# Moving five input differences from GpSimd to VectorE in a one-core audio tower kernel

## The chip, the cores and the metric

The kernel runs on one core of a Trainium2 chip. The metric is the time of one execution in microseconds (us), taken as the median of three runs. Time within a profile is counted from the first instruction of the span. The engines are TensorE (PE; its weight loads are PEld), VectorE (DVE), ScalarE (ACT), GpSimd (POOL) and SyncE (SP), which here issues nearly all DMAs.

## The reference

Sixteen sequences of 375 steps with 256 features go through three stages in float32: a context projection over the steps 0, 3 and 6 behind each output step, a gated linear recurrence behind a layer norm, and a feed-forward network with binarised weights behind a second layer norm.

```
h = concat(x[t], x[t+3], x[t+6]) @ W.T + b                 # 369 steps remain
h = h + attn(layernorm(h));  h = h + ffn(layernorm(h))

attn: gate, u = split(z @ Wi.T);  u = causal_conv4(u) + conv_b
      forget, inp = split(u @ Wg.T + bg)
      alpha = exp(-8 softplus(base) sigmoid(forget)); beta = sqrt(1 - alpha^2 + 1e-6)
      s[t] = alpha[t] s[t-1] + beta[t] sigmoid(inp[t]) u[t]
      return (gelu(gate) * s) @ Wo.T
ffn:  gelu(z @ binarize(w1).T + b1) @ binarize(w2).T + b2
```

## The kernel before

Each engine has its own instruction stream, written out by hand, with semaphores between them. A loop `body(i, p)` runs over i = 0 to 15; p is the parity of i. One turn of it carries work of several sequences at once: the recurrence of sequence i, the projection, norm and convolution of sequence i+1, the feed-forward network of sequence i-1, and the input terms of a later sequence. The turns 2 to 13 are alike; 0, 1, 14 and 15 differ in places. Nothing is scheduled by a tool: an engine's order is the order of the calls in its `body`, and an engine waits wherever the next instruction's semaphore has not come.

Products are made in single precision from two parts: ScalarE writes a rounded high part (`..._h`), another engine the rest as a low part (`..._l`), and TensorE adds three products (two for the binarised weights). `split_product` (L1188) issues all of them.

**The input terms.** From sequence 3 on, the projection is made from five combinations of shifted inputs, the tile `v` (5 terms of 2 x 123 elements). Three steps make them: `x_differences` (five subtractions of two slices of `x_raw`, on GpSimd, L381 to L385), `x_combine` (three fused multiply-adds on VectorE, L853, L855 and L858, of which the first waits for all five differences), and the split: `terms_high` on ScalarE (L528, writes `v_h`) and `terms_low` on GpSimd (L390, writes `v_l`). TensorE reads both in `A`, a turn later. `x_split` counts the low parts, and a load of a later input waits for it on SP.

**VectorE's turn**, in order: the projection's outputs and the first norm of i+1 (`tok_outputs`, `moments`, `norm` L909), `x_combine(i + 2)`, the recurrence's input product (`input_term` L955), its scaling (L968), the scans (`recur` L975) with the low part `xa_l` (L915) between them, the product with the gate (`gated` L981), the low part of the gated state (`y_low` L986, named u_l in the trace because it reuses that tile), the low parts of the feed-forward activations (`ffn_low` L996, a large half of 2214 elements and a small one of 738), the convolution's taps (`conv` L930) around the small half, the low part of its result (`u_low` L950, three instructions), then the attention sum (L1003), the second norm and the scaling of the feed-forward output.

**ScalarE's turn** behind the gate: the high part of the gated state (L661), that of the large half (L648), the gelu of the gate (L578) and the first tap (L570), the high part of the small half (L648), `terms_high` (L528), the high parts of the convolution (L586). Then it waits for TensorE's forget gates and runs tanh (L597), the exponentials, and tanh again for the input gates, which the input product L955 needs.

**GpSimd's turn**: two small reciprocal roots for the first norm (L404), `terms_low(i + 2)` (L390), `x_differences(i + 3)`, the reciprocal root of the second norm, three sums (L419) and one more (L448).

**TensorE's turn** behind the input product: `B` (the convolution's input, needs xa_l), `D` (the output projection, whose first tile needs y_low), `F` (the feed-forward output, whose second half needs the small half of `ffn_low`), `C_forget` of the next turn (in nine groups of three matmuls: the first three groups, for output block 0, wait for one of the three `u_low` instructions each), then `A`, transposes, `C_input`, `E`.

Of the kernel before, what the change touches and what calls it, by code (L numbers as in the profile page):

```python
# [27 lines left out]
ALU = mybir.AluOpType  # L28
# [89 lines left out]
def at(i, k):  # L118

    return isinstance(i, int) and i == k  # L120


def tower(nc, xT, wtokT, wiT, wgT, woT, w1T, w2T, params, rows, out):
    with ExitStack() as ctx:
        def sb(name, shape, dt=F32):
            return ctx.enter_context(nc.sbuf_tensor(name, shape, dt))

        def sem(name):
            return ctx.enter_context(nc.semaphore(name))
# [23 lines left out]
        x_raw = sb("x_raw", [P, 2, KX, T_IN])  # L153
        v = sb("v", [P, 5, KX, TT])
# [42 lines left out]
        in_x = [sem("in_x0"), sem("in_x1")]  # L197
# [15 lines left out]
        x_hi, x_split = sem("x_hi"), sem("x_split")  # L213
        x_diff, x_terms = sem("x_diff"), sem("x_terms")
# [45 lines left out]
        def delays(a, d):  # L260

            at0 = X_AT[d % NR] + NR * (d // NR)
            return a[:, :, at0:at0 + TT]
# [39 lines left out]
        def exists(i):  # L303

            return not isinstance(i, int) or 0 <= i < NSEQ
# [52 lines left out]
        def _(pool):  # L358
# [11 lines left out]
            def split_x(n, p):  # L370

                pool.wait_ge(x_hi, n + 1)
                hi, lo = (x1_h, x1_l) if at(n, 1) else (x_h[:, :, :], x_l[:, :, :])
                pool.tensor_tensor(lo, x_raw[:, p], raw(hi), ALU.subtract).then_inc(x_split, 1)

            def x_differences(n, p):

                pool.wait_ge(in_x[p], 8 * (n - p) + 16)
                pool.wait_ge(x_split, n)
                x = x_raw[:, p]  # L380
                pool.tensor_tensor(v[:, 1], delays(x, 3), delays(x, 1), ALU.subtract).then_inc(x_diff, 1)  # L381
                pool.tensor_tensor(v[:, 2], delays(x, 4), delays(x, 2), ALU.subtract).then_inc(x_diff, 1)
                pool.tensor_tensor(v[:, 0], delays(x, 2), delays(x, 0), ALU.subtract).then_inc(x_diff, 1)
                pool.tensor_tensor(v[:, 3], delays(x, 2), delays(x, 1), ALU.subtract).then_inc(x_diff, 1)
                pool.tensor_tensor(v[:, 4], delays(x, 3), delays(x, 2), ALU.subtract).then_inc(x_diff, 1)  # L385

            def terms_low(n):

                pool.wait_ge(x_hi, n + 1)
                pool.tensor_tensor(v_l[:, :, :, :].rearrange("p j k t -> p (j k t)"),  # L390
                                   v[:, :, :, :].rearrange("p j k t -> p (j k t)"),
                                   raw(v_h[:, :, :, :]).rearrange("p j k t -> p (j k t)"),
                                   ALU.subtract).then_inc(x_split, 1)

            def tok_sums():

                pool.wait_ge(alpha_sum, 2)
                pool.tensor_tensor(tok_r, raw(flat_gh[:, 0:NJ * DIM]), raw(flat_gl[:, 0:NJ * DIM]),
                                   ALU.add).then_inc(tok_whole, 1)

            def rsqrt(n, which, tiles=slice(0, NT)):

                pool.wait_ge(veps_ready[which], norm_step(n, which, tiles))
                pool.tensor_tensor(rstd[which][0:TT, tiles], var_eps[which][0:TT, tiles], mhalf[0:TT, tiles],  # L404
                                   ALU.pow).then_inc(rstd_ready[which], 1)

            def residual(n, p):

                if at(n, 0):
                    pool.wait_ge(h2_ready, NT)  # L410
                else:
                    rsqrt(n, 1)
                    pool.wait_ge(xn2_ready, 3 * n + NT)
                if at(n, 1):
                    pool.wait_ge(gw_lo, 3)
                if not at(n, 0) and not at(n, 1):
                    pool.wait_ge(out_stored[p], 8 * (n - p))
                for t in range(NT):
                    ins = pool.tensor_tensor(outb[0:TT, p, t], h[0:TT, n % NH, t], row[0:TT, 1], ALU.add)  # L419
                ins.then_inc(outb_ready, 1)  # L420
                if at(n, 0):
                    rsqrt(0, 1)

            def body(i, p):
                if at(i, 1):
                    residual(0, 0)
                    tok_sums()
                if exists(i + 1) and not at(i, 0):
                    rsqrt(i + 1, 0, slice(0, 2))
                    rsqrt(i + 1, 0, slice(2, NT))  # L430
                if at(i, 0):
                    split_x(2, p)
                if at(i, 1):
                    x_differences(3, 1)
                if not at(i, 0) and exists(i + 2):
                    terms_low(i + 2)
                if not at(i, 0) and exists(i + 3):
                    x_differences(i + 3, 1 - p)
                if not at(i, 0):
                    residual(i, p)  # L440
                if exists(i - 1):
                    finish(i - 1, 1 - p)

            def finish(n, p):

                pool.wait_ge(outb_ready, n + 1)
                pool.wait_ge(ffn_scaled, n + 1)
                pool.tensor_tensor(outb[0:TT, p], outb[0:TT, p], ffn_s[0:TT], ALU.add).then_inc(out_ready, 1)  # L448
# [38 lines left out]
            fold_w2()  # L487
            pool.wait_ge(in_row, 16)
            steps(body)


# [263 lines left out]
        def _(dve):  # L755
# [62 lines left out]
            def tok_outputs(n, stage):  # L818
# [24 lines left out]
                else:  # L843
# [2 lines left out]
                    out(8, 2, dve.scalar_tensor_tensor(out=hn[:, 2], in0=m3, scalar=4.0, in1=hn[:, 2],  # L846
                                                       op0=ALU.mult, op1=ALU.add))

            def x_combine(n, p):

                k = n - DIRECT
                dve.wait_ge(x_diff, 5 * k + 5)
                dve.scalar_tensor_tensor(out=v[:, 0:3:2], in0=v[:, 0:2], scalar=-2.0, in1=v[:, 1:3],  # L853
                                         op0=ALU.mult, op1=ALU.add).then_inc(x_terms, 1)
                dve.scalar_tensor_tensor(out=v[:, 3], in0=v[:, 3], scalar=-2.0, in1=v[:, 4],  # L855
                                         op0=ALU.mult, op1=ALU.add).then_inc(x_terms, 1)
                dve.wait_ge(x_terms, 3 * k + 2)
                dve.scalar_tensor_tensor(out=v[:, 4], in0=delays(x_raw[:, p], 1), scalar=-2.0, in1=v[:, 4],  # L858
                                         op0=ALU.mult, op1=ALU.add).then_inc(x_terms, 1)
# [252 lines left out]
            def body(i, p):  # L1112
                if at(i, 0):
                    return first(i, p)
                if at(i, NSEQ - 1):
                    return last(i, p)
                if at(i, 1):
                    input_term(i)
                    add_tok(2, 0, (0,))
                    add_att(0, 0)  # L1120
                    add_tok(2, 0, (1,))
                    norm(0, 0, 1, xn, xn2_ready, t2_done)
                    moments(2, 0, slice(0, 2))
                    add_tok(2, 0, (2,))
                    xb_low(0)
                else:
                    tok_outputs(i + 1, 0)
                    moments(i + 1, 0, slice(0, 2))
                    tok_outputs(i + 1, 1)
                    xb_low(i - 1)  # L1130
                moments(i + 1, 0, slice(2, NT))
                norm(i + 1, 1 - p, 0, xn, xn1_ready, t1_done, slice(0, 2))
                norm(i + 1, 1 - p, 0, xn, xn1_ready, t1_done, slice(2, NT))
                if not at(i, 1):
                    if exists(i + 2):
                        x_combine(i + 2, p)
                    input_term(i)
                scale_input(i, 0, 2)
                scale_input(i, 2, 3)
                recur(i, range(0, 1))  # L1140
                xa_low(i + 1, BANK_T1)
                recur(i, range(1, KH))
                gated(i, p)
                if at(i, 1):
                    x_combine(3, 1)
                y_low(i)
                ffn_low(i - 1, 0)
                conv(i + 1, (1,))
                ffn_low(i - 1, 1)
                conv(i + 1, (2, 3))  # L1150
                u_low(i + 1)
                if at(i, 1):
                    mix_weights()
                    mixed_low()
                add_att(i, p)
                norm(i, p, 1, xn, xn2_ready, t2_done)
                scale_ffn(i - 1)

            steps(body)
            n = NSEQ - 1  # L1160
            p = n % 2
# [405 lines left out]
```

## Time and profile before

| | us |
|---|---|
| median of 3 runs | 640.26 (640.24 to 640.54) |
| the profiled execution | 642.84 |
| its span, first to last instruction | 641.0 |

| engine | busy us | share of the span | instructions |
|---|---|---|---|
| PE | 599.2 | 93% | 3976 |
| DVE | 545.3 | 85% | 1184 |
| ACT | 438.8 | 68% | 646 |
| POOL | 215.3 | 34% | 213 |

The profiled execution is 2.58 us longer than the median of the runs, and 1.84 us of it lie outside the span. Busy times overlap, and matmuls are pipelined, so a busy PE is not a PE at its peak. An idle stretch carries the name of what released it.

### The profile page before, as it was taken

Reading aid. Unit: us, or ns where it says so; the run is one execution under the profiler, and the core shown is the slowest. Engines: PE = TensorE matmul, PEld = TensorE weight load, DVE = VectorE, ACT = ScalarE, POOL = GpSimd, SP = SyncE. Lnnn points to the kernel's source line nnn. Section 1 sums busy time; section 2 is a strip of 40 time slices with the busy share of each in tenths; the row PEclk is TensorE's granted clock in tenths of the full one; section 3 lists DMA queues with packets and bytes.
Section 4 is the critical chain, followed back from the end, with each engine's and each line's share of the span. In section 5 each row is a group of like instructions: output and inputs, shape, how many; then the busy total and the mean of one; then the engine's idle time right before and its main releaser. Section 6 shows DMA issues by size and latency. Waiting matters only on the chain.

```text
span 641.0 us, 10539 instructions
## 1 busy us (share of the span) xinstructions
PE 599.2 (93%) x3976; PEld 575.4 (90%) x3976; DVE 545.3 (85%) x1184; ACT 438.8 (68%) x646; POOL 215.3 (34%) x213
## 2 busy tenths in 40 slices
PE   9998698999999999999999999999999999999895
PEld 8897697989999899999989999999989999999785
DVE  5875889889899988889889888989988898988764
ACT  5687674866858596685859578585958768685842
POOL 4313434316061432507043350704334070410230
PEclk9999889999999999999999999999999999999988
DMA  8300000101001010100101010010101000000001
GB/s 321 121 1 25 0 1 1 48 2 30 21 1 48 1 49 2 34 15 2 48 2 49 1 36 13 3 48 1 49 0 42 8 6 20 1 24 1 25 1 47
DMA packets 5918, 18.38 MB, mean 29 GB/s; under 512 B 582, under 2 KB 951, under 8 KB 5484
## 3 DMA queue, kind: packets, MB, share of 16 engines
q1 hardware_dynamic: 5580, 17.43, 8.3%
q8 instruction: 31, 0.51, 0.3%
q10 hardware_dynamic: 288, 0.28, 0.1%
q14 instruction: 19, 0.16, 0.1%
HBM read 11.67 MB, written 6.05 MB: 28 GB/s over the span
## 4 chain that ended last, share of the span: by engine, by line
DVE 37%; issue 20%; POOL 18%; ACT 16%; PE 7%; DMA 1%; ACTq 0%; DVEq 0%; POOLq 0%; SPq 0%
PE ps L1188 7%; POOL v_l L390 6%; ACT g_h L648 5%; DVE state L975 4%; POOL rstd L404 4%; ACT uc L570 4%; DVE xn L909 3%; DVE state L968 3%; DVE state L981 3%; DVE stats L829 3%; DVE state L955 2%; ACT v_h L528 2%; DVE xa_l L915 2%; DVE sums L1014 2%; DVE xb_l L961 2%
## 5 line engine op out<-in xcount | busy, mean ns | idle before, releaser
L390 POOL TENSOR_TENSOR v_l<-v,v_h 128x1230 fp32r<-128x1230 f32 x13 | 38.0, 2924 | 221.4 <-ACT v_h L528 221.4
L1188 PE MATMUL ps<-u_h,wg_h 128*128 128x370 f32 x288 | 101.1, 351 | 7.3 <-DVE u_l L950 5.7
L1188 PE MATMUL ps<-u_l,wg_h 128*128 128x370 f32 x288 | 95.6, 332 | 0.0
L1188 PE MATMUL ps<-u_h,wg_l 128*128 128x370 f32 x288 | 95.4, 331 | 0.0
L1188 PE MATMUL ps<-xb_h,w_sign 128*128 128x370 f32 x256 | 88.2, 345 | 2.9 <-DVE xb_l L961 2.8
L1188 PE MATMUL ps<-w_sign,g_l 128*123 128x256 f32 x384 | 89.3, 281 | 0.0
L1188 PE MATMUL ps<-w_sign,g_h 128*123 128x256 f32 x384 | 89.2, 281 | 0.0
L1188 PE MATMUL ps<-xb_l,w_sign 128*128 128x370 f32 x256 | 86.5, 338 | 0.0
L930 DVE SCALAR_TENSOR_TENSOR uc<-ps,par,uc 128x368 f32<-128x368 f32 (+2 forms) x144 | 77.0, 593 | 2.0 <-ACT uc L570 1.6
L404 POOL TENSOR_TENSOR rstd<-var_eps,mhalf 123x3 f32<-123x3 f32 (+2 forms) x46 | 35.9, 780 | 124.3 <-DVE var_eps L901 124.3
L639 ACT ACTIVATE g<-ps,par,alpha 128x369 f32<-128x369 f32 x128 | 75.2, 695 | 2.4 <-PE ps L1188 2.4
L1188 PE MATMUL ps<-xa_h,wi_h 128*128 128x370 f32 x192 | 65.1, 339 | 10.1 <-DVE xa_l L915 9.9
L597 ACT ACTIVATE decay<-ps,half_bg 128x369 f32<-128x369 f32 x48 | 26.7, 571 | 63.8 <-PE ps L1188 63.8
L1188 PEld LDWEIGHTS ps<-u_h,wg_h 128*128 128x128 f32 x288 | 54.1, 188 | 17.8 <-DVE u_l L950 16.8
L1188 PEld LDWEIGHTS ps<-w_sign,g_l 128*123 128x123 f32 x384 | 69.2, 184 | 0.1
L1188 PEld LDWEIGHTS ps<-w_sign,g_h 128*123 128x123 f32 x384 | 69.1, 184 | 0.0
L1188 PE MATMUL ps<-xa_l,wi_h 128*128 128x370 f32 x192 | 63.7, 332 | 0.0
L1188 PE MATMUL ps<-xa_h,wi_l 128*128 128x370 f32 x192 | 63.7, 332 | 0.0
L996 DVE TENSOR_TENSOR g_l<-g,g_h 128x738 fp32r<-128x738 f32 (+1 forms) x36 | 54.7, 1523 | 9.7 <-ACT g_h L648 9.5
L1188 PEld LDWEIGHTS ps<-u_l,wg_h 128*128 128x128 f32 x288 | 54.4, 189 | 0.0
L1188 PEld LDWEIGHTS ps<-u_h,wg_l 128*128 128x128 f32 x288 | 54.3, 188 | 0.0
L1188 PEld LDWEIGHTS ps<-xb_h,w_sign 128*128 128x128 f32 x256 | 49.7, 194 | 4.2 <-issue 2.9
(174 smaller groups left out, 1649.7 us busy)
## 6 DMA issues: line engine op xcount, KB each, us to landing
x_raw<-xT SPq DMA_DIRECT2D x16, 375.0 KB, 8.9
out<-sums SPq DMA_DIRECT2D x15, 369.0 KB
g<-wgT SPq DMA_DIRECT2D x1, 1152.0 KB, 10.6
sums<-w1T SPq DMA_DIRECT2D x1, 1024.0 KB, 6.2
g<-w2T SPq DMA_DIRECT2D x1, 1024.0 KB, 5.1
sums<-wtokT SPq DMA_DIRECT2D x2, 384.0 KB, 6.4
uc<-wiT SPq DMA_DIRECT2D x1, 768.0 KB, 8.5
beta<-woT SPq DMA_DIRECT2D x1, 384.0 KB, 7.8
```

Source lines behind the costliest of these rows:

```text
L390: pool.tensor_tensor(v_l[:, :, :, :].rearrange("p j k t -> p (j k t)"), v[:, :, :, :].rearrange("p j k t -> p (j k t)"), raw(v_h[:, :, :, ...
L404: pool.tensor_tensor(rstd[which][0:TT, tiles], var_eps[which][0:TT, tiles], mhalf[0:TT, tiles], ALU.pow).then_inc(rstd_ready[which], 1)
L570: act.activation(uc[:, n % 2, c], ps[:, BANK_U[c], 0:T], ACT.Identity, scale=par[:, S_CONVW + TAPS * c + 3:S_CONVW + TAPS * c + 4], bias=p ...
L597: act.activation(dst, ps[:, fg_banks(n)[m], 0:T], ACT.Tanh, scale=0.5, bias=half_bg[:, m:m + 1]).then_inc(tanh_ready, 1)
L639: act.activation(g[:, c], ps[:, e_banks(n)[c], 0:T], ACT.Gelu, scale=alpha1[:, c:c + 1], bias=par[:, S_B1 + c:S_B1 + c + 1]).then_inc(g_re ...
L648: act.activation(g_h[:, a:b], g[:, a:b], ACT.Copy).then_inc(g_hi, 1)
L829: dve.bn_stats(stats[0][0:TT, t], hn[:, t]).then_inc(bn_ready[0], 1)
L909: dve.tensor_scalar(xn[0:TT, t], h[0:TT, n % NH, t], mean[which][0:TT, t:t + 1], rstd[which][0:TT, t:t + 1], ALU.subtract, ALU.mult).then_ ...
L930: dve.scalar_tensor_tensor(out=uc[:, n % 2, c, d:T], in0=ps[:, BANK_U[c], 0:T - d], scalar=par[:, w:w + 1], in1=uc[:, n % 2, c, d:T], op0= ...
L975: dve.tensor_tensor_scan(state[:, c], decay[:, n % 2, c], state[:, c], 0.0, ALU.mult, ALU.add).then_inc(scanned, 1)
L996: dve.tensor_tensor(g_l[:, a:b], g[:, a:b], raw(g_h[:, a:b]), ALU.subtract).then_inc(g_lo, 1)
L1188: ins = pe.matmul(acc, a, b, start=(first and k == 0), stop=(last and k == len(pairs) - 1))
```

## The change

`x_differences` moves from GpSimd's stream to VectorE's, and `x_combine` moves with it, from ahead of the input product to behind the product with the gate. VectorE now makes the differences of sequence i+2 in the turn in which it combines them; before, GpSimd made those of sequence i+3 one turn ahead. GpSimd keeps `terms_low`. In turn 1 the combination stood behind the gate already, and now the five differences stand ahead of it. No matmul, no DMA and no ScalarE instruction is added, removed or moved in its own stream.

```diff
@@ GpSimd
-            def x_differences(n, p):
-
-                pool.wait_ge(in_x[p], 8 * (n - p) + 16)
-                pool.wait_ge(x_split, n)
-                x = x_raw[:, p]
-                pool.tensor_tensor(v[:, 1], delays(x, 3), delays(x, 1), ALU.subtract).then_inc(x_diff, 1)
...
-                pool.tensor_tensor(v[:, 4], delays(x, 3), delays(x, 2), ALU.subtract).then_inc(x_diff, 1)
@@ GpSimd, body
-                if at(i, 1):
-                    x_differences(3, 1)
                 if not at(i, 0) and exists(i + 2):
                     terms_low(i + 2)
-                if not at(i, 0) and exists(i + 3):
-                    x_differences(i + 3, 1 - p)
@@ VectorE
+            def x_differences(n, p):
+
+                dve.wait_ge(in_x[p], 8 * (n - p) + 16)
+                dve.wait_ge(x_split, n)
+                x = x_raw[:, p]
+                dve.tensor_tensor(v[:, 1], delays(x, 3), delays(x, 1), ALU.subtract).then_inc(x_diff, 1)
...
+                dve.tensor_tensor(v[:, 4], delays(x, 3), delays(x, 2), ALU.subtract).then_inc(x_diff, 1)
@@ VectorE, body
                 if not at(i, 1):
-                    if exists(i + 2):
-                        x_combine(i + 2, p)
                     input_term(i)
...
                 gated(i, p)
-                if at(i, 1):
-                    x_combine(3, 1)
+                if exists(i + 2):
+                    x_differences(i + 2, p)
+                    x_combine(i + 2, p)
                 y_low(i)
```

VectorE, one like turn before, from the combination to the first low part of the feed-forward network (`xa_l`, `u_l` and `g_l` are low parts; `ps` is PSUM).

```order
L853 SCALAR_TENSOR_TENSOR v<-v 128x2x246
L855 SCALAR_TENSOR_TENSOR v<-v 128x246
L858 SCALAR_TENSOR_TENSOR v<-x_raw,v 128x246
L955 SCALAR_TENSOR_TENSOR state<-state,uc 128x1107
L968 TENSOR_TENSOR state<-state,beta 128x738
L968 TENSOR_TENSOR state<-state,beta 128x369
L975 SCALAR_TENSOR_TENSOR state<-decay,state 128x369
L915 TENSOR_TENSOR xa_l<-ps,xa_h 128x369 x2
L975 SCALAR_TENSOR_TENSOR state<-decay,state 128x369 x2
L981 TENSOR_TENSOR state<-state,gate 128x1107
L986 TENSOR_TENSOR u_l<-state,u_h 128x1107
L996 TENSOR_TENSOR g_l<-g,g_h 128x2214
```

The three instructions of the combination (L853, L855, L858) leave this place.

VectorE's stream now, from the product with the gate on (its line numbers are those of the changed kernel: L977 is the product with the gate, L982 `y_low`, L992 `ffn_low`, L926 the taps).

```order
L977 TENSOR_TENSOR state<-state,gate 128x1107
L839 TENSOR_TENSOR v<-x_raw 128x246
L840 TENSOR_TENSOR v<-x_raw 128x246
L841 TENSOR_TENSOR v<-x_raw 128x246
L842 TENSOR_TENSOR v<-x_raw 128x246
L843 TENSOR_TENSOR v<-x_raw 128x246
L849 SCALAR_TENSOR_TENSOR v<-v 128x2x246
L851 SCALAR_TENSOR_TENSOR v<-v 128x246
L854 SCALAR_TENSOR_TENSOR v<-x_raw,v 128x246
L982 TENSOR_TENSOR u_l<-state,u_h 128x1107
L992 TENSOR_TENSOR g_l<-g,g_h 128x2214
L926 SCALAR_TENSOR_TENSOR uc<-ps,par,uc 128x368 x3
```

Eight instructions now stand between the product with the gate and `y_low`, and the input product follows the norm directly.

GpSimd, one like turn before, with the low part of the terms and the five differences behind it.

```order
L390 TENSOR_TENSOR v_l<-v,v_h 128x1230
L381 TENSOR_TENSOR v<-x_raw 128x246
L382 TENSOR_TENSOR v<-x_raw 128x246
L383 TENSOR_TENSOR v<-x_raw 128x246
L384 TENSOR_TENSOR v<-x_raw 128x246
L385 TENSOR_TENSOR v<-x_raw 128x246
L404 TENSOR_TENSOR rstd<-var_eps,mhalf 123x3
```

The five differences (L381 to L385) leave this place. GpSimd now (L379 is the low part of the terms, L393 the reciprocal root, L408 and L433 the sums).

```order
L379 TENSOR_TENSOR v_l<-v,v_h 128x1230
L393 TENSOR_TENSOR rstd<-var_eps,mhalf 123x3
L408 TENSOR_TENSOR sums<-h,row 123x256 x3
L433 TENSOR_TENSOR sums<-sums 123x768
L393 TENSOR_TENSOR rstd<-var_eps,mhalf 123x2
```

Behind the low part of the terms comes the second norm's root at once.

## Rows read from the trace of the kernel before

**Rows 1.** The page: its span and the chain that ended last, by engine.

```profile
span 641.0 us, 10539 instructions
...
DVE 37%; issue 20%; POOL 18%; ACT 16%; PE 7%; DMA 1%; ACTq 0%; DVEq 0%; POOLq 0%; SPq 0%
```

**Rows 2.** Timeline, VectorE, turn 8: start us, us, engine, line, operation, count [idle before].

```profile
346.67 0.67 DVE L853 SCALAR_TENSOR_TENSOR v<-v 128x492 f32<-128x492 f32 x1
...
347.69 0.42 DVE L858 SCALAR_TENSOR_TENSOR v<-x_raw,v 128x246 f32<-128x246 f32 x1
348.02 1.30 DVE L955 SCALAR_TENSOR_TENSOR state<-state,uc 128x1107 f32<-128x1107 f32 x1
...
354.27 1.31 DVE L981 TENSOR_TENSOR state<-state,gate 128x1107 f32<-128x1107 f32 x1
357.07 1.40 DVE L986 TENSOR_TENSOR u_l<-state,u_h 128x1107 fp32r<-128x1107 f32 x1 [1.49 <-ACT u_h L661]
359.01 2.47 DVE L996 TENSOR_TENSOR g_l<-g,g_h 128x2214 fp32r<-128x2214 f32 x1 [0.54 <-ACT g_h L648]
...
362.92 0.92 DVE L996 TENSOR_TENSOR g_l<-g,g_h 128x738 fp32r<-128x738 f32 x1
363.76 3.13 DVE L930 SCALAR_TENSOR_TENSOR uc<-ps,par,uc 128x367 f32<-128x367 f32 x6
366.81 2.97 DVE L950 TENSOR_TENSOR u_l<-uc,u_h 128x369 fp32r<-128x369 f32 x3
```

**Rows 3.** Timeline, ScalarE, turn 8: the terms' high part, and the next turn's first tanh.

```profile
362.29 1.27 ACT L528 ACTIVATE v_h<-v 128x1230 fp32r<-128x1230 f32 x1
...
370.64 0.57 ACT L597 ACTIVATE decay<-ps,half_bg 128x369 f32<-128x369 f32 x1 [3.20 <-PE ps L1188]
```

**Rows 4.** Timeline, GpSimd, turn 8: low part, one of five differences, the second norm's root.

```profile
363.63 2.93 POOL L390 TENSOR_TENSOR v_l<-v,v_h 128x1230 fp32r<-128x1230 f32 x1 [17.32 <-ACT v_h L528]
...
367.38 1.02 POOL L382 TENSOR_TENSOR v<-x_raw 128x246 f32<-128x246 f32 x1
...
372.65 0.86 POOL L404 TENSOR_TENSOR rstd<-var_eps,mhalf 123x3 f32<-123x3 f32 x1 [1.82 <-DVE var_eps L901]
```

**Rows 5.** Source L909 (durations: ns min/median/max), then timeline of GpSimd and VectorE, turn 1.

```profile
L909 DVE TENSOR_SCALAR xn<-h,mean,rstd x96: 401/410/3504, 18.6 to 619.4; 123x256 f32<-123x256 f32 x96
...
72.47 3.42 POOL L398 TENSOR_TENSOR sums<-g_h,g_l 128x1536 f32<-128x1536 f32 x1
...
72.53 3.50 DVE L909 TENSOR_SCALAR xn<-h,mean,rstd 123x256 f32<-123x256 f32 x1 [0.17 <-POOL rstd L404]
```

**Rows 6.** Timeline, VectorE and ScalarE, end of turn 13 and turn 14.

```profile
551.81 1.44 DVE L950 TENSOR_TENSOR u_l<-uc,u_h 128x369 fp32r<-128x369 f32 x3
...
568.12 1.31 DVE L955 SCALAR_TENSOR_TENSOR state<-state,uc 128x1107 f32<-128x1107 f32 x1 [0.88 <-ACT state L597]
574.38 1.31 DVE L981 TENSOR_TENSOR state<-state,gate 128x1107 f32<-128x1107 f32 x1
...
554.31 0.57 ACT L597 ACTIVATE decay<-ps,half_bg 128x369 f32<-128x369 f32 x1 [1.87 <-PE ps L1188]
```

**Rows 7.** Timeline, PE: first matmul of D (turns 8 and 13), C_forget of turn 14.

```profile
358.62 0.35 PE L1188 MATMUL ps<-wo_h,u_h 128*123 128x256 f32 x1
...
543.63 0.35 PE L1188 MATMUL ps<-wo_h,u_h 128*123 128x256 f32 x1
...
552.58 0.34 PE L1188 MATMUL ps<-u_h,wg_h 128*128 128x370 f32 x1
...
553.60 0.34 PE L1188 MATMUL ps<-u_h,wg_h 128*128 128x370 f32 x1
```

**Rows 8.** Timeline, VectorE: turn 1's gate and combination, turn 2's gate.

```profile
89.44 1.31 DVE L981 TENSOR_TENSOR state<-state,gate 128x1107 f32<-128x1107 f32 x1
90.67 0.66 DVE L853 SCALAR_TENSOR_TENSOR v<-v 128x492 f32<-128x492 f32 x1
...
132.31 1.31 DVE L981 TENSOR_TENSOR state<-state,gate 128x1107 f32<-128x1107 f32 x1
```

More of the change, by code:

```diff
@@ L374, in split_x @@
                 pool.tensor_tensor(lo, x_raw[:, p], raw(hi), ALU.subtract).then_inc(x_split, 1)
-            def x_differences(n, p):
-                pool.wait_ge(in_x[p], 8 * (n - p) + 16)
-                pool.wait_ge(x_split, n)
-                x = x_raw[:, p]
-                pool.tensor_tensor(v[:, 1], delays(x, 3), delays(x, 1), ALU.subtract).then_inc(x_diff, 1)
-                pool.tensor_tensor(v[:, 2], delays(x, 4), delays(x, 2), ALU.subtract).then_inc(x_diff, 1)
-                pool.tensor_tensor(v[:, 0], delays(x, 2), delays(x, 0), ALU.subtract).then_inc(x_diff, 1)
-                pool.tensor_tensor(v[:, 3], delays(x, 2), delays(x, 1), ALU.subtract).then_inc(x_diff, 1)
-                pool.tensor_tensor(v[:, 4], delays(x, 3), delays(x, 2), ALU.subtract).then_inc(x_diff, 1)
             def terms_low(n):
@@ L847, in tok_outputs @@
                                                        op0=ALU.mult, op1=ALU.add))
+            def x_differences(n, p):
[3 more added lines that the diff above has]
+                dve.tensor_tensor(v[:, 1], delays(x, 3), delays(x, 1), ALU.subtract).then_inc(x_diff, 1)
+                dve.tensor_tensor(v[:, 2], delays(x, 4), delays(x, 2), ALU.subtract).then_inc(x_diff, 1)
+                dve.tensor_tensor(v[:, 0], delays(x, 2), delays(x, 0), ALU.subtract).then_inc(x_diff, 1)
+                dve.tensor_tensor(v[:, 3], delays(x, 2), delays(x, 1), ALU.subtract).then_inc(x_diff, 1)
+                dve.tensor_tensor(v[:, 4], delays(x, 3), delays(x, 2), ALU.subtract).then_inc(x_diff, 1)
             def x_combine(n, p):
```

## The prediction

> **What bounds the kernel now.** I read the page first: a span of 641.0 us, and a chain in which VectorE has the largest part, GpSimd 18% [rows 1]. Then the timelines of one like turn, engine by engine, because an average over the span does not tell which wait ends last. I count from the start of the product with the gate, T; in turn 8 that is 354.27 [rows 2]. The reader should see four things.
>
> First, the loop. From turn 2's gate at 132.31 [rows 8] to turn 14's at 574.38 [rows 6] lie 442.07 us, twelve periods of 36.84 us on average. The forecast is a new length for them.
>
> Second, GpSimd's differences are no bound by themselves. The chain view runs through them, but the root that follows them stood idle for 1.82 us for VectorE's variance [rows 4].
>
> Third, they hurt VectorE. The three low parts L950 take 2.97 us while GpSimd makes differences [rows 2], and 1.44 us at the end of turn 13, where there are none [rows 6]. A difference under them takes 1.02 us [rows 4]. Both engines lose, in turn.
>
> Fourth, what such a meeting costs when one instruction is long. The norm's L909 takes 0.41 us at the median. Issued 0.06 us behind GpSimd's L398, which runs for 3.42 us, it took 3.50 us and ended 0.14 us after it [rows 5]. So this is no sharing at half speed: whoever comes second waits until the first is done. The taps L930 do not suffer: six of them under the low part L390 take 3.13 us, about 0.5 us each [rows 2, 4]; they read one operand from PSUM.
>
> **The change, part by part.**
>
> *Removed from GpSimd:* five differences a turn. Their idle reader gains nothing, as said; L950 gains 2.97 - 1.44 = 1.53 us if nothing else meets it.
>
> *Removed ahead of the input product:* x_combine, from L853's start at 346.67 to L955's at 348.02, 1.35 us [rows 2]. Turn 14 has no combination and shows what this is worth: L955 there waits 0.88 us for ScalarE's tanh [rows 6]. The path through TensorE and ScalarE then sets the gate, at 574.38 - 554.31 = 20.07 us after the turn's first tanh [rows 6].
>
> *Added behind the gate:* VectorE goes on at T+1.23 (90.67 - 89.44 [rows 8]). A fused instruction of the differences' size, L858, lets the next start after 0.33 us and itself takes 0.42 us [rows 2]. The differences read two SBUF operands of the same size, so I take five as 4 x 0.33 + 0.42, with 0.03 for the semaphore 1.77 us. Bounds: 0.29 us each (half of L853's 0.67 us for twice the size, less 0.08 of overlap with the next, estimated from the gate's 1.31 us and the next start 1.23 us behind it [rows 8]), 1.61 in all; or 0.42 each, 2.1. GpSimd is idle there: 17.32 us of waiting end with L390 [rows 4]. With the combination's 1.35 us, y_low starts at T+4.35 instead of T+2.80; 1.49 us of that were a wait for ScalarE anyway [rows 2]. It takes 1.40 us and lets the next start 0.08 before its end, so the large half of ffn_low starts at T+5.67 instead of T+4.74. The small half stands 3.91 us behind it (362.92 - 359.01 [rows 2]): **T+9.58** instead of T+8.65.
>
> *The collision.* GpSimd's low part L390 starts at 363.63, **T+9.36**, and runs 2.93 us, to T+12.29 [rows 4]. It follows the high part L528 [rows 3], the end of an unbroken ScalarE run which the change does not touch, since the terms are now ready at T+4.35 and read at T+8.02. Before, the small half stood 0.71 us ahead of it. Now it comes 0.22 us behind (0.06 with the lower bound), both operands in SBUF like L950. By the third and fourth points it waits for all of L390. L909 ended 0.14 us after its blocker, 0.27 short of its own 0.41; from 0.92 I take off 0.12 and get an end at T+13.09, where the bounds are 12.9 and 13.2. The taps behind it start at T+13.01, and L950 stands 3.05 us behind them (366.81 - 363.76 [rows 2]): T+16.06, against T+12.54.
>
> The Trainium skill, "SBUF — State Buffer", section "Who interferes with whom", states the rule: a VectorE instruction with two SBUF inputs and a GpSimd instruction that reads SBUF exclude each other, and whichever issues first keeps the port for the whole instruction. The rows above agree for L909; had they shown two engines at half speed, which L950's doubling alone would allow, the time would be that of the first rival below.
>
> *What the collision sets.* L950 ends at T+16.06 + 1.44 = T+17.50. TensorE's three groups of block 0 follow: the first when the first L950 is done (T+16.59, 0.06 for the semaphore), then 0.51 us each (553.60 - 552.58 for two [rows 7]) and about 0.10 for starting from idle (an estimate: 0.35 us for a matmul of 256 columns after a wait, 0.34 for one of 370 without [rows 7]). The third starts at T+17.77; tanh follows 0.71 us behind (554.31 - 553.60 [rows 6, 7]): T+18.48. Add 20.07: the next gate is at **T+38.55**. VectorE's own path is earlier: it lost 2.0 us at L950's end (T+17.50 against 366.81 + 2.97 = T+15.51) and gained 1.35, while the wait of 0.88 us in turn 14 gives it room. TensorE's wait for the small half, about 1.2 us in F, ends before L950 does and costs nothing more.
>
> *Sum.* Twelve periods (turns 2 to 13) of 38.55 are 462.6 us, +20.5. Turn 1 meets the same collision; behind it 2.0 us of delay stand against 1.35 us of combination gone from turn 2 and against vector work behind L950 that GpSimd no longer blocks: I take 0, within 2. Behind turn 14's gate nothing changes. The waits for SP's load and for x_split were met a turn earlier, and move nothing. The profiled execution would go from 642.84 to 663.3; the median, 2.58 us lower, from 640.26 to **660.8 us**.
>
> **The rivals.**
>
> *The small half gets in first, or L390 only slows it (faster).* Place: T+9.36 on GpSimd. It decides if ffn_low's small half starts more than 0.22 us earlier than I work out, or if the block is shared. Then L950 runs from T+13.5 without GpSimd, and TensorE is the path. D's first matmul comes 0.15 us behind y_low's end (358.62 - 358.47 [rows 2, 7]): T+5.75 + 0.15 = T+5.9, against T+4.35. D to C_forget takes 552.58 - 543.63 = 8.95 us [rows 7]: T+14.85. First tanh 1.73 us later (554.31 - 552.58 [rows 6, 7]), gate 20.07 after that: T+36.65. Twelve periods are 439.8, 2.3 us less; turn 1 may give 1 to 2 more: about **637 us**. For it: 0.22 us is little, and the bound leaves 0.06. Against it: L909 lost with a lag of 0.06, and the order is the same in every turn, for both chains count from the gate.
>
> *Loss and gain cancel.* If the block ends about a microsecond before L390 does, L950 ends about where it did, and the period stays near 36.9: **640 us**, no change. For it: L909's end leaves the exact moment of release open. Against: it would have to be early by a third of the instruction, and L909 shows an end 0.14 us behind.
>
> **How the numbers follow.** The collision as worked out has 0.84, the small half first or a shared port 0.11, a cancelling 0.05. What a measurement of this kernel can tell from no change is about 0.2%, 1.3 us. So slower by more than that has 0.84, no change 0.05, faster 0.11. The range must hold nearly all of the likeliest case to hold the time 8 times in 10: a period uncertain by 0.7 us (release from 12.9 to 13.2, the differences from 1.61 to 2.1, which moves y_low and D but not the blocked half, TensorE's restart, and its granted clock behind longer waits) is 8 us over twelve turns, with turn 1 about 10: 650 to 671 us. The other sign lies outside it.
>
> **What would show it.** In the changed profile: the small half of ffn_low takes about 3.5 us instead of 0.92, in 13 turns, starting some 0.2 us behind GpSimd's low part; five differences between gate and combination, 0.33 us apart; y_low without a wait for ScalarE; the three low parts L950 in 1.44 us; gates 38.55 us apart; D waiting some 1.5 us for y_low, and F for the small half. The prediction is wrong if the small half still takes 0.92 us, if it takes 3.5 but TensorE's first tanh group is not late, or if the granted clock falls below full speed in the like turns.

## The result and the profile after

| | before | changed |
|---|---|---|
| median of the runs, us | 640.37 (640.24 to 640.54, 4 runs) | 659.58 (657.33 to 661.12, 4 runs) |
| the profiled execution, us | 642.84 | 660.02 |
| its span, us | 641.0 | 658.1 |

The changed kernel takes 1.0297 times as long, with a 95% interval of 1.0266 to 1.0328.

The page of the changed kernel: its span, the engines' busy time, and the chain by engine.

```profile
span 658.1 us, 10539 instructions
...
PE   595.1 (90%) x3976; PEld 577.0 (88%) x3976; DVE 575.9 (88%) x1249; ACT 439.3 (67%) x646; POOL 159.8 (24%) x148
...
DVE 41%; issue 22%; ACT 16%; PE 16%; POOL 2%; DMA 1%; SPq 0%; DVEq 0%; ACTq 0%; POOLq 0%
```

GpSimd goes from 18% of the chain [rows 1] to 2%, and the kernel is slower. VectorE has 30.6 us more busy time. The groups of its low parts say where they are.

The groups of instructions by line and shape, VectorE of the changed kernel (busy us, mean ns of one | idle before them).

```profile
L992 DVE TENSOR_TENSOR g_l<-g,g_h 128x738 fp32r<-128x738 f32 x22 | 51.6, 2349 | 2.0 <-ACT g_h L633 1.8
...
L946 DVE TENSOR_TENSOR u_l<-uc,u_h 128x369 fp32r<-128x369 f32 x48 | 23.4, 533 | 1.5 <-ACT u_h L571 1.3
```

Before, the 22 small halves had 20.2 us of busy time and the 48 low parts of the convolution 41.5. So the one group gained 18.1 us, as the change promises, and the other lost 31.4: 22 instructions of the same shape and the same operands went from 923 ns on average to 2349, because 12 of them took about 3.54 us. The differences, 65 instructions of 0.41 us that overlap a little, fill 22.2 us; the groups not shown gave about 5 us of that back, which leaves the 30.6.

Timeline of VectorE in turn 8 of the changed kernel; the last row is the next turn's gate.

```profile
360.70 1.31 DVE L977 TENSOR_TENSOR state<-state,gate 128x1107 f32<-128x1107 f32 x1
361.93 0.41 DVE L839 TENSOR_TENSOR v<-x_raw 128x246 f32<-128x246 f32 x1
362.25 0.41 DVE L840 TENSOR_TENSOR v<-x_raw 128x246 f32<-128x246 f32 x1
...
363.67 0.67 DVE L849 SCALAR_TENSOR_TENSOR v<-v 128x492 f32<-128x492 f32 x1
...
365.04 1.30 DVE L982 TENSOR_TENSOR u_l<-state,u_h 128x1107 fp32r<-128x1107 f32 x1
366.26 2.46 DVE L992 TENSOR_TENSOR g_l<-g,g_h 128x2214 fp32r<-128x2214 f32 x1
368.63 1.61 DVE L926 SCALAR_TENSOR_TENSOR uc<-ps,par,uc 128x368 f32<-128x368 f32 x3
370.16 3.54 DVE L992 TENSOR_TENSOR g_l<-g,g_h 128x738 fp32r<-128x738 f32 x1
373.62 3.12 DVE L926 SCALAR_TENSOR_TENSOR uc<-ps,par,uc 128x367 f32<-128x367 f32 x6
376.66 1.44 DVE L946 TENSOR_TENSOR u_l<-uc,u_h 128x369 fp32r<-128x369 f32 x3
...
399.14 1.31 DVE L977 TENSOR_TENSOR state<-state,gate 128x1107 f32<-128x1107 f32 x1
```

Timeline of GpSimd, ScalarE and TensorE in the same turn: the low part of the terms, the next turn's first tanh, the first matmul of D and the one of F that waits.

```profile
370.07 2.84 POOL L379 TENSOR_TENSOR v_l<-v,v_h 128x1230 fp32r<-128x1230 f32 x1 [16.88 <-ACT v_h L513]
...
379.08 0.57 ACT L582 ACTIVATE decay<-ps,half_bg 128x369 f32<-128x369 f32 x1 [1.79 <-PE ps L1183]
...
366.49 0.35 PE L1183 MATMUL ps<-wo_h,u_h 128*123 128x256 f32 x1 [1.52 <-DVE u_l L982]
...
373.75 0.38 PE L1183 MATMUL ps<-w_sign,g_h 128*123 128x256 f32 x1 [1.01 <-DVE g_l L992]
```

The small half is issued at 370.16, 0.09 us behind GpSimd's low part. It takes 3.54 us instead of 0.92 [rows 2], and ends at 373.70, 0.79 us behind its blocker's end at 372.91. The trace shows it as one long busy instruction, with no idle time and no releaser; a wait of this kind is seen only by laying the two engines' rows side by side. Everything behind it is late: the taps, L946, tanh at T+18.38. From there to the next gate it is 20.06 us, as into turn 14 before, where no combination stood ahead of the input product either [rows 6], so the gates lie 38.44 us apart (360.70 to 399.14).

One turn is different. Timeline of VectorE, turn 2 and the gate of turn 3, and GpSimd's row in turn 2.

```profile
131.89 1.31 DVE L977 TENSOR_TENSOR state<-state,gate 128x1107 f32<-128x1107 f32 x1
...
141.38 0.91 DVE L992 TENSOR_TENSOR g_l<-g,g_h 128x738 fp32r<-128x738 f32 x1
...
168.44 1.31 DVE L977 TENSOR_TENSOR state<-state,gate 128x1107 f32<-128x1107 f32 x1
...
141.58 3.42 POOL L379 TENSOR_TENSOR v_l<-v,v_h 128x1230 fp32r<-128x1230 f32 x1 [16.31 <-ACT v_h L513]
```

Here the small half came first, by 0.20 us, and took 0.91 us; GpSimd waited (3.42 us), and the period was 36.55 us. Eleven periods of 38.45 us and this one make 459.48 us from turn 2's gate to turn 14's, against 442.07 before.

### The profile page after: what moved, and what is told of

The parts are those of the page before. It is cut to its first block, busy times and chain, and to the rows that moved or that the text cites. A ratio compares the mean times of both kernels' runs of the same rounds, so it can differ in the third digit from the quotient of the medians.

```text
span 658.1 us, 10539 instructions
## 1 busy us (share of the span) xinstructions
PE 595.1 (90%) x3976; PEld 577.0 (88%) x3976; DVE 575.9 (88%) x1249; ACT 439.3 (67%) x646; POOL 159.8 (24%) x148
## 2 busy tenths in 40 slices
DMA packets 5918, 18.38 MB, mean 28 GB/s; under 512 B 582, under 2 KB 951, under 8 KB 5484
## 4 chain that ended last, share of the span: by engine, by line
DVE 41%; issue 22%; ACT 16%; PE 16%; POOL 2%; DMA 1%; SPq 0%; DVEq 0%; ACTq 0%; POOLq 0%
PE ps L1183 16%; DVE g_l L992 9%; DVE uc L926 8%; DVE state L971 4%; ACT decay L598 3%; DVE state L964 3%; ACT state L582 3%; DVE state L951 2%; ACT beta L613 2%; DVE u_l L982 2%; DVE xa_l L911 2%; ACT L712 1%; ACT xb_h L591 1%; ACT decay L582 1%; DVE v L849 1%
## 5 line engine op out<-in xcount | busy, mean ns | idle before, releaser
L1183 PE MATMUL ps<-u_h,wg_h 128*128 128x370 f32 x288 | 99.2, 345 | 5.7 <-DVE u_l L946 5.7
L1183 PE MATMUL ps<-w_sign,g_h 128*123 128x256 f32 x384 | 90.8, 284 | 12.2 <-DVE g_l L992 12.2
L379 POOL TENSOR_TENSOR v_l<-v,v_h 128x1230 fp32r<-128x1230 f32 x13 | 37.5, 2883 | 220.7 <-ACT v_h L513 220.7
L992 DVE TENSOR_TENSOR g_l<-g,g_h 128x738 fp32r<-128x738 f32 (+1 forms) x36 | 86.0, 2391 | 2.5 <-ACT g_h L633 2.4
L393 POOL TENSOR_TENSOR rstd<-var_eps,mhalf 123x3 f32<-123x3 f32 (+2 forms) x46 | 35.9, 780 | 199.5 <-DVE var_eps L897 199.5
L926 DVE SCALAR_TENSOR_TENSOR uc<-ps,par,uc 128x368 f32<-128x368 f32 (+2 forms) x144 | 76.9, 589 | 2.0 <-ACT uc L555 1.6
L571 ACT ACTIVATE u_h<-uc 128x369 fp32r<-128x369 f32 x48 | 23.3, 513 | 81.9 <-DVE uc L926 81.8
L1183 PE MATMUL ps<-wo_h,u_h 128*123 128x256 f32 x135 | 39.9, 295 | 21.1 <-DVE u_l L982 19.1
```

The source lines that it names most:

```text
L571: act.activation(u_h[:, c, 0:T], uc[:, n % 2, c], ACT.Copy).then_inc(u_hi, 1)
L926: dve.scalar_tensor_tensor(out=uc[:, n % 2, c, d:T], in0=ps[:, BANK_U[c], 0:T - d], scalar=par[:, w:w + 1], in1=uc[:, n % 2, c, d:T], op0= ...
L992: dve.tensor_tensor(g_l[:, a:b], g[:, a:b], raw(g_h[:, a:b]), ALU.subtract).then_inc(g_lo, 1)
L1183: ins = pe.matmul(acc, a, b, start=(first and k == 0), stop=(last and k == len(pairs) - 1))
```

## The experiments

The theory: the only cost is the order of two instructions, since the small half arrives just behind GpSimd's low part. Rival one: the eight instructions between gate and `y_low` cost by themselves (D starts later). Rival two: moving the combination or the differences is wrong in itself. In the diffs, lines with + are added to the kernel that is named, lines with - taken out.

### The order alone, by a semaphore

The changed kernel; GpSimd's low part also waits for the small half of the same turn.

```diff
                 pool.wait_ge(x_hi, n + 1)
+                pool.wait_ge(g_lo, 2 * (n - 3) + 2)
                 pool.tensor_tensor(v_l[...
```

> The changed kernel, but GpSimd's low part of the terms also waits until VectorE's small half of ffn_low is done. Collision theory: the small half takes 0.92 us in every turn, GpSimd's low part runs about T+10.4 to T+13.3 (T is the start of the product with the gate), just ahead of the three low parts u_l; each period is that of the changed kernel's own turn 2, where the small half got in first: 168.44 - 131.89 = 36.55 us instead of 38.45. Eleven such periods save 21 us and turn 1 about 2: some 637 us. Rival, that the 1.75 us of added VectorE work and the later y_low cost the time themselves: 657 to 661 us, as the changed kernel.

Measured: 633.98 us (633.59 to 634.71), 0.9905 times the kernel before (0.9889 to 0.9922). Timeline of VectorE and GpSimd, turn 8.

```profile
356.71 0.92 DVE L993 TENSOR_TENSOR g_l<-g,g_h 128x738 fp32r<-128x738 f32 x1
...
357.77 2.85 POOL L380 TENSOR_TENSOR v_l<-v,v_h 128x1230 fp32r<-128x1230 f32 x1 [18.20 <-DVE g_l L993]
```

A wait was added, nothing taken away, and the kernel is 25.6 us faster than the changed one. The period is 36.53 us, so the collision is worth 1.92 us of each. Rival one falls: the eight instructions are all there, and TensorE's D still waits 1.52 us for `y_low` in turn 8. Not all of the 25.6 us is the collision. Between the two traces lie 26.2 us, of which turn 1 gives 2.6 and the eleven periods 21.1; 1.45 us lie in turn 0 and 1.2 behind the last product with the gate, where nothing collides. The first rival of the prediction gave 36.65 us for this case and 637 us in all.

### The order alone, by half a microsecond

The changed kernel; GpSimd first clears a spare tile of 20 columns three times, which keeps its low part back by about 0.5 us and waits for no other engine.

```diff
+                for k in range(3):
+                    pool.memset(nudge[:, :], 0.0).then_inc(nudged, 1)
+                    pool.wait_ge(nudged, 3 * (n - 3) + k + 1)
                 pool.tensor_tensor(v_l[...
```

> The changed kernel, but GpSimd makes three small memsets of an unused tile, each waiting for the one before, ahead of its low part of the terms, some 0.3 us. If the order of start decides who waits, by the 0.09 us between GpSimd's low part and the small half in the changed kernel's trace, then the small half gets in first, takes 0.92 us, and GpSimd's low part waits instead: 36.5 us a period, about 637 us. If the two would block each other whatever the order, or another wait sets the period: 657 to 661 us.

Measured: three runs of 632.73, 634.29 and 635.14 us, 0.9903 times the kernel before (0.9886 to 0.992). A fourth execution, the profiled one, took 1449.7 us. Its matmuls on the convolution's high part took 675 ns on average instead of 345, its periods 87.20 us, and the low part started 1.69 us behind the small half, so the two do not meet in it and it is no test of the order. Why it was so slow is open. The same kernel once more:

> The nudge once more, for a profile of an undisturbed execution: GpSimd's low part starts some 0.3 us later than in the changed kernel, behind the small half's start at T+9.46; the small half takes 0.92 us, the low part is the one that waits and takes about 3.5 us; periods of 36.5 us. If instead the small half still takes 3.5 us, the order of start decides nothing.

Measured: 632.56 us. Timeline of VectorE and GpSimd, turn 8.

```profile
356.41 0.92 DVE L996 TENSOR_TENSOR g_l<-g,g_h 128x738 fp32r<-128x738 f32 x1
...
356.27 0.46 POOL L381 MEMSET nudge<- 128x20 f32 x3 [17.00 <-ACT v_h L517]
356.81 3.22 POOL L383 TENSOR_TENSOR v_l<-v,v_h 128x1230 fp32r<-128x1230 f32 x1
```

The lag is turned round (the small half is 0.40 us ahead), and now GpSimd pays: its low part takes 3.22 us instead of 2.85, and nobody waits for it. It was expected at about 3.5; it starts when the small half is nearly half done. Delaying one engine by half a microsecond of useless work makes the kernel nearly 4% faster, with no other engine told to wait.

### A shorter blocker

The changed kernel; GpSimd's low part in two instructions of 615 elements.

```diff
-                pool.tensor_tensor(v_l[...
+                half = 5 * KX * TT // 2
+                for cols in (slice(0, half), slice(half, 2 * half)):
+                    ins = pool.tensor_tensor(v_l[...][:, cols], v[...][:, cols], raw(v_h[...])[...][:, cols], ALU.subtract)
+                ins.then_inc(x_split, 1)
```

> The changed kernel with GpSimd's low part cut into two instructions of 615 elements. Block by instruction: the small half waits only for the first, some 1.45 us, and takes about 2.2 us instead of 3.5; GpSimd's second piece waits for it. The three low parts u_l start about T+14.6 instead of T+15.96, the period is about 36.9 to 37.1 instead of 38.45, some 642 us. Rival, that VectorE waits as long as GpSimd has any piece queued: as the changed kernel, 657 to 661 us. Rival, sharing at half speed: the small half would take about 1.8 us with or without the cut, and the time would not move.

Measured: 643.49 us (642.83 to 644.66), 1.0052 times the kernel before (1.0037 to 1.0067), with periods of 37.12 us. Timeline of VectorE and GpSimd, turn 3.

```profile
175.87 2.23 DVE L995 TENSOR_TENSOR g_l<-g,g_h 128x738 fp32r<-128x738 f32 x1
...
175.80 3.68 POOL L381 TENSOR_TENSOR v_l<-v,v_h 128x615 fp32r<-128x615 f32 x2 [16.87 <-ACT v_h L516]
```

All 26 pieces of GpSimd's low part by their source line (ns min/median/max, first and last start).

```profile
L381 POOL TENSOR_TENSOR v_l<-v,v_h x26: 1511/1857/2222, 97.4 to 548.5; 128x615 fp32r<-128x615 f32 x26
```

The small half now waits for one piece (1.52 us) only, and then the second piece waits for the small half (2.2 us). A block lasts for one instruction; then the engine that waits gets its turn. 1.33 of the 1.92 us come back (38.45 to 37.12). The Trainium skill, "SBUF — State Buffer", section "Who interferes with whom", has a VectorE instruction with two SBUF inputs contend with a GpSimd instruction that reads SBUF, and speaks of a lock that the first one holds to its end; the small half's 3.54 us behind a blocker of 2.84 and 2.23 behind one of 1.52 agree.

### The parts of the change alone

The kernel before; only the combination goes behind the gate, and the differences stay on GpSimd under `u_low`.

```diff
                 if not at(i, 1):
-                    if exists(i + 2):
-                        x_combine(i + 2, p)
                     input_term(i)
...
                 gated(i, p)
-                if at(i, 1):
-                    x_combine(3, 1)
+                if exists(i + 2):
+                    x_combine(i + 2, p)
                 y_low(i)
```

> The kernel before with x_combine alone moved behind the product with the gate; the differences stay on GpSimd, behind its low part. The combination's 1.35 us fit into y_low's wait of 1.49 us for ScalarE, so y_low and both halves of ffn_low stand where they stood and there is no collision with the low part; u_l is still blocked by the differences (2.97 us). The input product waits for ScalarE: first tanh at T+16.37 plus 20.07 us gives 36.44 us a period instead of 37.0, some 634 to 636 us. Rival, that the combination ahead of the input product was hidden anyway: 640 us.

Measured: 634.3 us (633.18 to 635.5), 0.9907 times the kernel before (0.9892 to 0.9922), with periods of 36.47 us. The move of the combination is a gain by itself: it leaves the stretch ahead of the input product for the 1.49 us in which `y_low` waited for ScalarE [rows 2].

The changed kernel; differences and combination both go ahead of the input product, where the combination stood before, so that the small half keeps its old place.

```diff
                 if not at(i, 1):
+                    if exists(i + 2):
+                        x_differences(i + 2, p)
+                        x_combine(i + 2, p)
                     input_term(i)
...
                 gated(i, p)
-                if exists(i + 2):
-                    x_differences(i + 2, p)
-                    x_combine(i + 2, p)
+                if at(i, 1):
+                    x_differences(3, 1)
+                    x_combine(3, 1)
```

> The changed kernel with differences and combination both ahead of the input product (turns 2 to 13), still on VectorE: the same added VectorE work, but the small half of ffn_low stands at T+8.65 again, ahead of GpSimd's low part, and y_low is not late. Collision theory: no block; u_l ends 1.5 us earlier; VectorE reaches the input product 1.75 + 1.35 us later than in turn 14 of the kernel before, where it waited 0.88 us: a period of 35.1 + 2.2 = 37.3 us, some 643 to 646 us. Rival, that the added VectorE work is what costs, wherever it stands: 657 us or more.

Measured: 650.68 us (650.29 to 651.77), 1.0155 times the kernel before (1.0136 to 1.0174). Most periods came as expected, at 37.24 us. The sum missed: turn 1 took 45.66 us, with a small half of 3.52 us in it, and in turns 4, 7 and 11 the period was 38.24 to 38.34. In these three TensorE ran slowly around the gate. Timeline of TensorE, the start of B in turns 3 and 4.

```profile
169.21 0.43 PE L1186 MATMUL ps<-xa_h,wi_h 128*128 128x370 f32 x1 [2.30 <-DVE xa_l L911]
169.48 0.33 PE L1186 MATMUL ps<-xa_h,wi_l 128*128 128x370 f32 x1
...
206.44 0.68 PE L1186 MATMUL ps<-xa_h,wi_h 128*128 128x370 f32 x1 [2.30 <-DVE xa_l L911]
206.92 0.51 PE L1186 MATMUL ps<-xa_h,wi_l 128*128 128x370 f32 x1
...
209.68 0.33 PE L1186 MATMUL ps<-xa_h,wi_l 128*128 128x370 f32 x1
```

Windows of turns 3, 4 and 7 (us, PE, PEld, DVE, ACT and POOL busy, granted clock, DMA share, GB/s).

```profile
168.00:172.00 4.00, 2.79 (x16) 2.79 (x17) 3.97 (x6) 0.00 (x0) 0.00 (x0) 1.00 0.01 4
...
207.00:211.00 4.00, 4.00 (x18) 4.00 (x17) 2.80 (x3) 1.13 (x1) 0.00 (x0) 0.67 0.00 0
320.00:324.00 4.00, 4.00 (x19) 4.00 (x19) 2.58 (x3) 1.35 (x2) 0.00 (x0) 0.71 0.00 0
```

From 206.92 to 209.68 nine matmuls are issued 0.31 us apart, against 0.17 at full clock in other turns: 1.2 us, about what these periods are longer by. The expectation of 643 to 646 us had neither this nor the collision of turn 1.

### The differences out of everybody's way

The kernel before, with the combination behind the gate as above, and GpSimd's differences held back until `u_low` is done.

```diff
             def x_differences(n, p):
                 pool.wait_ge(in_x[p], 8 * (n - p) + 16)
                 pool.wait_ge(x_split, n)
+                if n > DIRECT:
+                    pool.wait_ge(u_lo, 3 * (n - 2) + 3)
```

> The kernel before with x_combine behind the gate and GpSimd's differences held back until VectorE's three low parts u_l are done. If both collisions (differences with u_l, low part with the small half) are all that separates the kernel from turn 14's period of 35.1 us: 12 periods save 23 us, about 618 to 621 us. The differences then run under the second norm's sums, whose small instructions read two SBUF operands too; if each is blocked once by a difference of 0.6 us, up to 1 us a period comes back: 630 us. Rival, that the differences delay the second norm's root on GpSimd by more than that: as e2, 634 us.

Measured: **618.24 us** (617.38 to 618.73), 0.9645 times the kernel before (0.9623 to 0.9666): the fastest of all, and faster than both kernels of this case. Timeline of VectorE and GpSimd, turn 8.

```profile
343.01 1.42 DVE L988 TENSOR_TENSOR u_l<-state,u_h 128x1107 fp32r<-128x1107 f32 x1 [0.16 <-ACT u_h L663]
...
348.88 0.92 DVE L998 TENSOR_TENSOR g_l<-g,g_h 128x738 fp32r<-128x738 f32 x1
...
352.75 1.45 DVE L952 TENSOR_TENSOR u_l<-uc,u_h 128x369 fp32r<-128x369 f32 x3
...
349.59 2.91 POOL L392 TENSOR_TENSOR v_l<-v,v_h 128x1230 fp32r<-128x1230 f32 x1 [16.15 <-ACT v_h L530]
354.37 0.72 POOL L383 TENSOR_TENSOR v<-x_raw 128x246 f32<-128x246 f32 x1 [1.87 <-DVE u_l L952]
```

The combination fills `y_low`'s wait for ScalarE up to 0.16 us, the small half is in ahead of the low part, `u_low` takes 1.45 us instead of 2.97 [rows 2], and the period is 35.13 us.

The changed kernel; the differences stay on VectorE, but those of i+3 stand behind `u_low` (in turn 1 those of sequence 3 still stand behind the gate).

```diff
                 gated(i, p)
+                if at(i, 1):
+                    x_differences(3, 1)
                 if exists(i + 2):
-                    x_differences(i + 2, p)
                     x_combine(i + 2, p)
...
+                if exists(i + 3):
+                    x_differences(i + 3, 1 - p)
                 add_att(i, p)
```

> The changed kernel with only the combination behind the gate, and VectorE's differences of the sequence after it behind the three low parts u_l. No collision with GpSimd's low part, y_low not late. The 1.65 us stand on VectorE's path to the input product, which had 0.88 us to spare in turn 14: a period of about 35.1 + 0.8 = 35.9 us, 628 to 632 us. Rival, that added VectorE work costs in full: 36.75 us a period, 640 us; rival, that it costs as in the changed kernel: 659 us.

Measured: 630.14 us (629.1 to 632.39), 0.9836 times the kernel before (0.9811 to 0.9862), with periods of 35.78 us. The differences on VectorE cost 0.65 us a turn against GpSimd making them at the right moment (35.13), and are better than GpSimd making them under `u_low` (36.47). In turn 1, where they still stand behind the gate, the small half took 3.51 us. Rival two falls with these and with the combination moved alone: neither part of the change is wrong in itself. Where it stands decides, and not every other place gains: ahead of the input product the differences cost even without a collision (37.24 us a period against 37.00 before).

### The changed kernel once more

Unaltered, to see which turns collide.

> The changed kernel once more, unaltered: one execution with its profile. Theory: its time goes with the number of turns in which the small half gets in ahead of GpSimd's low part, 1.9 us for each; the first profile had one (turn 2) at 660.0 us. None gives 662, two give 658. Rival: if the number is the same and the time is not, the spread of 657 to 661 us comes from elsewhere, turns 0 and 1 first of all.

Measured: 659.98 us; again turn 2 alone had a short period (36.55 us), and the others 38.45. The idea that the runs differ (657.33 to 661.12 us) by the number of turns that escape is neither confirmed nor refuted, since both traces show one and take the same time. It stays open. What the traces of the other runs show is that the ends differ without any collision: turn 0 takes 28.72 to 30.20 us and the stretch behind the last product with the gate 30.03 to 31.98.

## Why the prediction was right, and which steps were not

**The collision** came as worked out: the block in full, D waiting 1.52 us for `y_low`, F 1.01 us for the small half, and the first tanh late by way of L946 and TensorE. Predicted T+13.09 for the end of the block, T+18.48 for tanh and 38.55 us for the period; measured T+13.00, T+18.38 and 38.45. That this wait carries the time is shown twice, by the semaphore and by half a microsecond of idle work. That the taps do not suffer held too: six take 3.12 us here, where GpSimd is idle beside them, and 3.13 under its low part in rows 2.

**The lag was thinner than predicted.** Of the 0.22 us between the low part and the small half 0.09 were there. The differences cost what was taken (`y_low` at T+4.34, predicted T+4.35), and GpSimd started at T+9.37 as read. The term that was off is `y_low` itself: in the kernel before, where it waits for ScalarE, it took 1.37 to 1.41 us a turn, and in the changed one, issued straight behind another instruction, 1.30 to 1.33. This is no price of waiting as such, since the input product takes 1.31 us behind a wait and 1.30 without, and the large half 2.47 and 2.46; its cause is open. The small half came 0.1 us earlier by it. Had this gone 0.1 us further, the prediction would have had the wrong sign.

**The 0.1 us in the period has another source.** The end of the block hangs on GpSimd's low part and not on `y_low`. The low part was taken at 2.93 us [rows 4] and took 2.84. In rows 4 it was itself the second of the two: it started at 363.63, while the small half ran until 363.84, and ended where the rule found below puts it (363.84 + 2.84 - 0.13 = 366.55). So the kernel before already had this collision, in the order that costs GpSimd less than 0.1 us, and the prediction took the blocked duration for the instruction's own.

**"The order is the same in every turn" was wrong.** Turn 2 escaped. Both chains count from the gate, but ScalarE's also waits for TensorE: in turn 2 GpSimd's low part started at T+9.69 instead of T+9.37, and the small half, at T+9.49, was ahead of it. Upstream, in the same stretch, TensorE had waited 1.99 us for VectorE, and its granted clock then fell (0.84 from 116 to 120 us, 0.73 from 120 to 124); B was late, and the gelu of the gate waited 0.19 us for it. The second trace of the changed kernel has the same fall, a wait of 0.20 us, and the same turn 2. In the run with GpSimd's low part in two instructions TensorE waited 2.01 us at this place as well, but its clock stayed at 1.00, the gelu did not wait, the low part started at T+9.37, and turn 2 collided like the others.

Windows of turn 1 (us, PE, PEld, DVE, ACT and POOL busy, granted clock, DMA share, GB/s), the changed kernel first, then the two instructions, with VectorE's and GpSimd's rows of their turn 2.

```profile
116.00:120.00 4.00, 2.37 (x13) 2.37 (x14) 3.83 (x11) 2.23 (x4) 3.34 (x4) 0.84 0.00 0
120.00:124.00 4.00, 4.00 (x20) 4.00 (x19) 3.76 (x16) 3.80 (x5) 1.25 (x2) 0.73 0.39 110
...
113.00:117.00 4.00, 1.99 (x15) 1.98 (x15) 3.83 (x12) 2.25 (x4) 2.95 (x4) 1.00 0.00 0
117.00:121.00 4.00, 3.57 (x22) 3.27 (x21) 3.76 (x15) 3.94 (x5) 1.68 (x2) 1.00 0.38 104
...
138.75 2.20 DVE L995 TENSOR_TENSOR g_l<-g,g_h 128x738 fp32r<-128x738 f32 x1
...
138.66 3.68 POOL L381 TENSOR_TENSOR v_l<-v,v_h 128x615 fp32r<-128x615 f32 x2 [15.97 <-ACT v_h L516]
```

This fits the delay as what turned the order, though no run takes away the delay alone: turn 1 of that run is also 1.3 us shorter.

**The sum** was 3.1 us too large between turn 2's gate and turn 14's: +17.4 instead of +20.5, of which 1.9 is turn 2 and 1.2 the 0.1 us a period of the low part. Turn 1 and the end moved by less than half a microsecond, as taken. So the profiled execution was predicted at 663.3 us and took 660.02. The median is nearer (660.8 predicted, 659.58 measured) because the profiled execution of before stood 2.5 us above its median and that of the changed kernel 0.4; the second was assumed to be like the first. This closeness is not the prediction's merit.

**The rival** of the small half getting in first was right as a mechanism: 36.53 us a period against 36.65, 634 us against 637. The missing 3 us are 1.4 in the twelve periods and for the most part turn 1 (its gate to turn 2's took 39.94 us, 42.87 before [rows 8]), which the rival put at 1 to 2.

The ledger by period, for the like turns: 37.00 before (36.84 on average with turn 13, which is shorter); 36.47 with the combination behind the gate; 35.13 with the differences held back as well; 36.53 with differences and combination behind the gate and no collision; 38.45 with it.

## What to carry to other kernels

Where two engines can block each other for a whole instruction, what counts is which of two starts comes first, and a change far from them can flip it: work out both starts from a common event, and let a semaphore decide a lag of a tenth of a microsecond, which a delay elsewhere can turn. Put the wait on the engine with slack, even if it then idles: the kernel with an added wait on GpSimd took 25.6 us less than the changed one, some 24 of them by the order, and another wait took 16 us off the kernel with the combination moved (634.3 to 618.24). An engine's share of the chain says nothing here; GpSimd's fell from 18% to 2% while the time rose.

## What was unexpected of the hardware

For these two instructions the end of the blocked one is very regular: its blocker's end, plus its own duration, less 0.12 to 0.15 us. This holds for the small half behind GpSimd (372.91 + 0.92 - 0.13 = 373.70), for GpSimd behind the small half in turn 2 (142.29 + 2.84 - 0.13 = 145.00), and for the run with the pause of half a microsecond (357.33 + 2.84 - 0.14 = 360.03). It is no rule for every pair: L909 of rows 5, which reads one tile and two columns of scalars, ended at its blocker's end plus its own 0.41 us, less 0.27.

With the eight instructions ahead of the input product, TensorE waits 2.2 to 2.3 us for xa_l in every like turn. In three of them the granted clock then fell, towards the lower of its two levels (1.2 of 2.4 GHz): 0.67 and 0.71 in the windows above, matmuls of 370 columns at 0.51 us instead of 0.33, and each of these periods is 1.0 to 1.1 us longer. Turn 3, with the same wait of 2.30 us, kept 1.00. What sets these turns apart is open. In the changed kernel the granted clock stood at 1.00 from turn 2's gate to turn 14's (131.89 to 591.37 us), through the waits of D, F and the first tanh groups, so its loss is not this one, and the fall that the prediction named as a sign against it did not come.
